# Two one-column operations of the last MLP go from VectorE to GpSimd, and two steps of the pipeline move

### Which function is being tuned?

```python
h = layernorm(x, ln1_g, ln1_b)
h = bitlinear(h, w1, b1)            # 256 -> 1024
h = jax.nn.gelu(h, approximate=False)
h = layernorm(h, ln2_g, ln2_b)
h = bitlinear(h, w2, b2)            # 1024 -> 256
x = x + h

def act_quant_fake(x):              # per token, inside bitlinear
    scale = 127.0 / jnp.clip(jnp.max(jnp.abs(x), axis=-1, keepdims=True), 1e-05)
    return jnp.clip(jnp.round(x * scale), -128.0, 127.0) / scale
```

### What was edited?

GpSimd makes the unit and its reciprocal (by a power of -1) in place of VectorE, in its step behind the rounding of a tile of x and ahead of the diagonal. VectorE adds the second product to x one step later, and TensorE makes this product one step later, behind the first product. `hn` has three buffers in place of two and `sc` four.

```diff
@@ -56,6 +56,7 @@
 READY = 2
 XT = T - 10
 OFFSETS = (0, TB, 2 * TB, XT, T)
+HSETS, SSETS = 3, 4
 MLP_ROWS = ("g1", "c1", "b1", "g2", "c2", "b2")
 EPS = 1e-5
 NEG = -1e9
@@ -1940,13 +1941,14 @@
         ha, sa, dg = sb["ha"], sb["sa"], sb["dg"]
         last = slice(T - ST, T)
         vr, powers = sbt("var", [P, ST]), sbt("powers", [P, ST])
+        minus = sbt("minus", [P, 1])
         own = range(XT, T)
         qat = [sb["qat_first"], sbt("qat_second", [P, 2, G, P], BF16)]
         ge = [sbt(f"ge{i}", [P, HID]) for i in range(2)]
-        hn = [sbt(f"hn{i}", [P, HID]) for i in range(2)]
+        hn = [sbt(f"hn{i}", [P, HID]) for i in range(HSETS)]
         sq = sbt("sq", [P, HID])
         se = [sbt(f"se{i}", [P, 8]) for i in range(2)]
-        sc = [sbt(f"sc{i}", [P, 8]) for i in range(2)]
+        sc = [sbt(f"sc{i}", [P, 8]) for i in range(SSETS)]
         qct = [sbt(f"qct{i}", [P, KH, P], BF16) for i in range(2)]
         pU = [sb["pS"][:, 2 * i:2 * i + 2, :].rearrange("p b n -> p (b n)") for i in range(2)]
         pC = pst("pC", [P, HID])
@@ -1957,8 +1959,9 @@
         LEAD = 6
         tile = lambda t: sb["x"][:, t, :]
         col = lambda s, n: s[:, n:n + 1]
-        def run(step):
-            for t in range(-LEAD, T):
+
+        def run(step, lag=0):
+            for t in range(-LEAD, T + lag):
                 step(t, t % 2, lambda k: 0 <= t + k < T)
 
         @block.sync
@@ -1971,7 +1974,8 @@
         @block.gpsimd
         def _(pool):
             pool.memset(powers[:], -0.5).then_inc(half_ok, 1)
-            pool.wait_ge(half_ok, 1)
+            pool.memset(minus[:], -1.0).then_inc(half_ok, 1)
+            pool.wait_ge(half_ok, 2)
             open_norm(pool, sb, last, vr[:], factor_step, ("rs_x", "nm_x"))
             close_norm(pool, sb, last, vr[:], powers[:], 0, factor_step, ("rs_x", "nm_x"))
 
@@ -1993,6 +1997,17 @@
                 pool.tensor_scalar(col(se[u], 3), col(se[u], 2), 1.0 / HID ** 3, EPS, ALU.mult, ALU.add).then_inc(var_ok, 1)
                 pool.wait_ge(var_ok, t + 1)
                 pool.tensor_tensor(col(se[u], 4), col(se[u], 3), powers[:, 0:1], ALU.pow).then_inc(rooted, 1)
+
+            def unit_h(t):
+                own = sc[t % SSETS]
+                pool.wait_ge(hmax_ok, t + 1)
+                pool.tensor_scalar(col(own, 1), col(own, 0), sb["clip"][:, 1:2], 1.0 / 127.0, ALU.max,
+                                   ALU.mult).then_inc(hs1_ok, 1)
+
+            def inverse_h(t):
+                own = sc[t % SSETS]
+                pool.wait_ge(hs1_ok, t + 1)
+                pool.tensor_tensor(col(own, 2), col(own, 1), minus[:], ALU.pow).then_inc(hs_ok, 1)
 
             def step(t, u, has):
                 if has(3):
@@ -2003,6 +2018,9 @@
                     root(t + 3, 1 - u)
                 if has(7) and t + 7 >= QUAD:
                     rounded(t + 7)
+                if has(2):
+                    unit_h(t + 2)
+                    inverse_h(t + 2)
                 if has(6) and t + 6 >= READY:
                     turned_scale(t + 6)
                 n = (t + 5) // 2
@@ -2052,7 +2070,7 @@
                 pe.wait_ge(qh_ok, t + 1)
                 count(pe, qct_sb, t)
                 for k in range(KH):
-                    mm = pe.transpose(pC[:, k * P:(k + 1) * P], hn[u][:, k * P:(k + 1) * P], sb["ident"][:])
+                    mm = pe.transpose(pC[:, k * P:(k + 1) * P], hn[t % HSETS][:, k * P:(k + 1) * P], sb["ident"][:])
                 mm.then_inc(qct_ps, 1)
 
             def down(t, u):
@@ -2067,14 +2085,12 @@
                     turn_h(t + 1, 1 - u)
                 if has(4) and t > -4:
                     up(t + 4, u)
-                if t == -1:
-                    down(0, 0)
+                if has(0):
+                    down(t, u)
                 if has(5) and t > -5:
                     if (t + 5) % 2 == 0:
                         turn_x((t + 5) // 2)
                     offset(t + 5, 1 - u)
-                if has(1) and t > -1:
-                    down(t + 1, 1 - u)
 
             run(step)
 
@@ -2090,7 +2106,8 @@
 
             def h_rounded(t, u):
                 act.wait_ge(hs_ok, t + 1)
-                act.activation(hn[u][:], hn[u][:], ACT.Copy, bias=MAGIC, scale=col(sc[u], 2)).then_inc(qh_ok, 1)
+                own = hn[t % HSETS][:]
+                act.activation(own, own, ACT.Copy, bias=MAGIC, scale=col(sc[t % SSETS], 2)).then_inc(qh_ok, 1)
 
             def squares(t, u):
                 act.wait_ge(gelu_ok, t + 1)
@@ -2135,35 +2152,28 @@
             def centre(t, u):
 
                 dve.wait_ge(mean_ok, t + 1)
-                count(dve, qct_ps, t - 1)
-                dve.scalar_tensor_tensor(hn[u][:], ge[u][:], col(se[u], 1), sb["g2"][:],
+                count(dve, qct_ps, t + 1 - HSETS)
+                dve.scalar_tensor_tensor(hn[t % HSETS][:], ge[u][:], col(se[u], 1), sb["g2"][:],
                                          ALU.add, ALU.mult).then_inc(centred, 1)
 
             def scale(t, u):
 
                 dve.wait_ge(rooted, t + 1)
                 dve.wait_ge(centred, t + 1)
-                dve.scalar_tensor_tensor(hn[u][:], hn[u][:], col(se[u], 4), sb["c2"][:],
+                own = hn[t % HSETS][:]
+                dve.scalar_tensor_tensor(own, own, col(se[u], 4), sb["c2"][:],
                                          ALU.mult, ALU.add).then_inc(affine, 1)
 
-            def largest_h(t, u):
+            def largest_h(t):
                 dve.wait_ge(affine, t + 1)
-                dve.tensor_reduce(col(sc[u], 0), hn[u][:], AX.X, ALU.max, apply_absolute_value=True).then_inc(hmax_ok, 1)
-
-            def unit_h(t, u):
-                dve.wait_ge(hmax_ok, t + 1)
-                dve.tensor_scalar(col(sc[u], 1), col(sc[u], 0), sb["clip"][:, 1:2], 1.0 / 127.0, ALU.max,
-                                  ALU.mult).then_inc(hs1_ok, 1)
-
-            def inverse_h(t, u):
-                dve.wait_ge(hs1_ok, t + 1)
-                dve.reciprocal(col(sc[u], 2), col(sc[u], 1)).then_inc(hs_ok, 1)
-
-            def result(t, u):
+                dve.tensor_reduce(col(sc[t % SSETS], 0), hn[t % HSETS][:], AX.X, ALU.max,
+                                  apply_absolute_value=True).then_inc(hmax_ok, 1)
+
+            def result(t):
                 dve.wait_ge(down_ps, t + 1)
                 if t in OFFSETS:
                     dve.wait_ge(sb["biased"][OFFSETS.index(t)], 16)
-                dve.scalar_tensor_tensor(tile(t), pY[:, 0:D], col(sc[u], 1), tile(t), ALU.mult, ALU.add).then_inc(y_ok, 1)
+                dve.scalar_tensor_tensor(tile(t), pY[:, 0:D], col(sc[t % SSETS], 1), tile(t), ALU.mult, ALU.add).then_inc(y_ok, 1)
 
             def units(t):
 
@@ -2182,18 +2192,16 @@
                     inverse_x(dve, sb, slice(q * QUAD, (q + 1) * QUAD), x_inverse)
 
             def step(t, u, has):
-                if has(0):
-                    result(t, u)
+                if has(-1):
+                    result(t - 1)
                 units(t)
                 if has(2):
                     scale(t + 2, u)
-                    largest_h(t + 2, u)
-                    unit_h(t + 2, u)
-                    inverse_h(t + 2, u)
+                    largest_h(t + 2)
                 if has(3):
                     centre(t + 3, 1 - u)
 
-            run(step)
+            run(step, 1)
 
 
 def build(nc, dram):
```

### Where does the old version spend its time?

The page is one execution under the profiler, slowest core; times in us unless marked ns, Lnnn a source line. Parts: engine busy times, 40 slices in busy tenths (PEclk is TensorE's granted clock), DMA queues, the critical chain, the costliest instruction groups (busy, mean ns, idle before and its releaser), DMA issues. The chain is left out here.

```text
span 925.7 us, 24179 instructions
## 1 busy us (share of the span) xinstructions
PE 813.8 (88%) x9224; PEld 675.8 (73%) x9224; DVE 721.7 (78%) x1407; ACT 629.0 (68%) x1170; POOL 578.7 (63%) x666
## 2 busy tenths in 40 slices
PE   5699999999689877888977779999998879999996
PEld 5588888887577766888877768888887745555564
DVE  3599998887666665666655479899899969999996
ACT  2488888877444423656654148988787769999995
POOL 2354878755246453255655398879998878777551
PEclk9699999999999999999989859999999999999997
DMA  8500111000012126455543476600300220004000
GB/s 265 106 3 3 48 47 37 2 2 2 31 67 92 73 80 206 126 151 169 156 142 101 140 269 93 93 2 3 44 6 7 43 35 22 25 30 80 30 29 28
DMA packets 48480, 66.88 MB, mean 72 GB/s; under 512 B 10096, under 2 KB 36336, under 8 KB 48368
## 3 DMA queue, kind: packets, MB, share of 16 engines
q1 hardware_dynamic: 31520, 36.97, 13.6%
q0 software_dynamic: 15232, 27.80, 12.0%
q10 hardware_dynamic: 1616, 0.58, 0.3%
HBM read 35.04 MB, written 26.10 MB: 66 GB/s over the span
## 5 line engine op out<-in xcount | busy, mean ns | idle before, releaser
L568 POOL TENSOR_TENSOR sm_a<-sm_a,mx_a 128x1232 f32<-128x1232 f32 x64 | 144.0, 2250 | 86.5 <-DVE mx_a L968 86.3
L1261 POOL DMA_INDIRECT mixed<-rep,qidx_f x80 | 79.6, 995 | 82.1 <-DVE rep L1861 58.4
L735 PE MATMUL pT_a<-ident,pr_a 128*128 128x128 f32 x640 | 92.8, 277 | 1.1 <-ACT pr_a L869 1.1
L968 DVE TENSOR_REDUCE mx_a<-sm_a 128x16 f32<-128x1232 f32 x64 | 91.9, 1436 | 2.2
L869 ACT ACTIVATE pr_a<-sm_a 128x1232 f32<-128x1232 f32 x64 | 79.1, 1235 | 12.0 <-POOL sm_a L568 12.0
L735 PEld LDWEIGHTS pT_a<-ident,pr_a 128*128 128x128 f32 x640 | 75.7, 144 | 2.9 <-ACT pr_a L869 1.9
L759 PE MATMUL pA_a<-aw,ot_a 128*128 128x256 f32 x256 | 66.2, 381 | 0.9 <-DVE x L986 0.9
L2040 PE MATMUL pS<-b,dg 128*128 128x512 f32 x124 | 60.0, 607 | 4.3 <-PEq L446 4.0
L1255 POOL DMA_INDIRECT slots<-sx,idx_f x32 | 31.8, 994 | 42.6 <-DVE idx_f L1713 34.1
L961 DVE TENSOR_TENSOR sm_a<-pS_a,mask 128x1232 f32<-128x1232 f32 x32 | 46.1, 1440 | 13.3 <-PE pS_a L721 10.7
L750 PE MATMUL pO_a<-rep,V 128*32 128x128 f32 x1024 | 52.2, 276 | 1.6 <-DVE ot_a L981 1.6
(11 more groups left out here) (376 smaller groups left out, 2672.7 us busy)
## 6 DMA issues: line engine op xcount, KB each, us to landing
sx<-slots SPq DMA_DIRECT2D x40, 272.0 KB
x<-x_in SPq DMA_DIRECT2D x4, 1024.0 KB, 11.1
x<-mixed POOLq DMA_DIRECT2D x4, 1024.0 KB, 10.2
out_x<-x SPq DMA_DIRECT2D x32, 128.0 KB, 1.7
rep<-gu_in SPq DMA_DIRECT2D x10, 256.0 KB, 2.8
slots<-zeros_f SPq DMA_DIRECT2D x9, 272.0 KB
aw<-aw_in SPq DMA_DIRECT2D x2, 1024.0 KB, 6.9
ha<-mixed SPq DMA_DIRECT2D x2, 1024.0 KB, 7.9
```

Of the source, the lines that this page charges most:

```text
L568: pool.tensor_tensor(heads, heads, mx[u][:].rearrange("p (h a) -> p h a", a=1).broadcast_to([P, HEADS, SK]), ALU.subtract).then_inc(shifte ...
L735: mm = pe.transpose(pT[:, (J * t + j) % 2, (n % 4) * P:(n % 4 + 1) * P], pr[u][:, g, c * P:(c + 1) * P], sb["ident"][:])
L968: dve.tensor_reduce(mx[u][:], sm[u][:].rearrange("p (h k) -> p h k", k=SK), AX.X, ALU.max).then_inc(maxed, 1)
L1261: pool.indirect_dma_start(dram["mixed"][:], bass.IndirectOffsetOnAxis(qidx[:, at:at + 1], 0), ys[q % 2][:, j, :], None).then_inc(out_moved ...
```

### How long did it take before?

| | |
|---|---|
| time, median of 3 runs | 930.07 us (926.87 to 932.77) |
| the profiled execution | 927.42 us, its span 925.7 us |
| granted TensorE clock, mean of the span | 0.95 |
| busy share of the span | PE 88%, DVE 78%, ACT 68%, GpSimd 63% |
| VectorE's result, line 2166, from 770 to 910 us | waited 4.4 us for the second product |
| inverse root on GpSimd, line 1995, from 790 to 900 us | 22 times, mean 567 ns |
| largest magnitude, line 2151 | 32 times, median 1220 ns, first at 761.7 us, last at 915.2 us |

### What did the forecast say?

It took a ring through ScalarE's squares, GpSimd's queue and ScalarE's rounding as the bound: 4.6 us plus a 1 us stall, 0.65 more a step over about 29 steps; 930 + 19 - 1 = 948 us, range 924 to 962.

### Faster or slower?

Run time went up by 3.8%.

The changed kernel takes 964.54 us (median of 10 runs, 957.71 to 973.39); the kernel before took 929.01 us in the same series (10 runs, 924.83 to 936.85). The ratio is 1.0377, with a 95% interval of 1.0336 to 1.0419: slower by 35 us. 948 us was forecast, with a range that ended at 962.

What follows compares the result with a forecast made beforehand.

Steps and rivals of the forecast that it cites:

- hardly more than 8 us could be won: In the MLP, ScalarE waits for VectorE only 5.8 us in 140, so about 8 us is all that can be won.
- The move's own saving on VectorE: In the MLP, unit and reciprocal (0.21 + 0.16 us) and small gaps leave VectorE, about 0.4 us a step.
- the result one step later removes VectorE's wait for the second product: On VectorE in the MLP, making the result one step later takes away this wait, 4.4 us in all.
- GpSimd stalls behind VectorE's centring and scaling: GpSimd slows beside VectorE's long two-operand instructions: negated mean 1.13 us against 0.22, row scaling 1.70 against a 732 ns median.
- it is the unit that stalls, behind the centring: VectorE centres at once behind the maximum, so GpSimd's unit starts just behind a 1.40 us instruction and stalls.
- The stall of about 1 us a step: One GpSimd stall of about 1 us in each MLP step lengthens the 4.6 us ring to 5.6.
- the sum for the ring: Squares 1.31, root 0.80, rounding 0.48, unit and reciprocal 0.80, ScalarE's rounding 1.04, waits about 0.2: 4.6 us a step.
- The ends: Outside the about 29 full steps of the MLP, 1 us less than before.
- 0.65 us more a step: The MLP step at 5.6 us exceeds the present one by 0.65, over about 29 full steps 19 us.

### Why was the prediction right in its direction and wrong in its size?

The main cause: GpSimd stalls behind VectorE's two long instructions, and the move puts its unit and reciprocal, with the root and the rounding of a tile of x that stand ahead of them, into a ring that sets the step. In this ring GpSimd waits for ScalarE's squares, makes root, rounding, unit and reciprocal, and ScalarE rounds its tile and makes the next squares. Without a stall a turn of it took 4.83 us, no more than the old step of 4.95; the stalls in it added 27.5 us over 30 turns. The step grew from 4.95 to 6.00 us over 31 steps: 32.4 of the 35.5 us by which the two profiled spans differ. With the two operations back on VectorE and all the rest of the change kept, the kernel took 930.8 us against 931.5 before; with nothing but the move it took 960.5 us. The forecast was 948 us, with a range up to 962, and 964.5 us were measured.

- That hardly more than 8 us could be won was argued from ScalarE's short wait for VectorE, 5.8 us in 140. With all the change but the move the ratio was 0.9979 (0.9918 to 1.0039), a gain too small to measure, while the profiled steps were 4.4 us shorter in all. Nothing here contradicts it. The move's own saving on VectorE was never seen, as GpSimd's loss buried it.
- That the result one step later removes VectorE's wait for the second product, 4.4 us, did not hold for the changed kernel. With all the change but the move, 4.1 us were left, though in two waits only; in the changed kernel the wait grew to 38.3 us, since TensorE stands behind the tile that ScalarE rounds late.
- That GpSimd stalls behind VectorE's centring and scaling was right, and was read from the trace before: a 0.22 us mean took 1.13 us. The Trainium skill, SBUF — State Buffer, section "SBUF: two separate sides", says that a VectorE operation with two SBUF inputs and a GpSimd operation that reads SBUF share a port pair, which the one that starts first holds for its whole length. The traces agree. In the ten of them, from 765 us on, each of the 297 GpSimd instructions that started 0.06 to 0.35 us behind the start of a centring or scaling took at least 0.8 us over its shortest time and ended behind it, and none of the 170 that started 0.03 to 0.3 us ahead of one and were still running did. None of 531 that started beside the maximum alone, and none of 133 beside VectorE's result, which reads one input from PSUM, stalled either.
- That it is the unit that stalls, behind the centring, was right only at times. In the changed kernel the variance (13.0 us above its shortest durations, summed), the reciprocal, the unit and the rounding took turns. With VectorE's result moved between the maximum and the centring the unit no longer stalled, but the rounding did, because root releases the scaling just ahead of it: the ratio stayed at 1.033.
- The stall of about 1 us a step was right as a mean (27.5 us in 30 turns, 0.92 a turn), but it did not fall once a turn: in the first half of the stage turns without a stall took 4.83 us, with one 5.4 to 5.7, with two 6.7 to 6.8.
- The step that failed is the sum for the ring, in two of its terms: "ring of 4.6 us a step even without a stall. One stall of about 1 us a step makes it 5.6". First, the turn without a stall is 4.83 us. From the root's start to the rounding's it is 0.93 us where 0.80 was counted, and unit, reciprocal and the hand-over to ScalarE are 1.00 where 0.80 was counted: the unit takes 0.30 us on GpSimd and not 0.2, and each hand-over between its operations about 0.1. Over 31 steps this is some 7 us. Second, the clock was put at nothing. In the second half of the stage, where steps of 5 and over 8 us alternate, TensorE waits so long for the rounded tile that its granted clock falls to the lower level five times between 863 and 922 us (mean 0.66 in one 5 us stretch). Five turns without any stall took 6.41 to 6.67 us there in place of 4.83, since ScalarE waited for TensorE's slower products: 8.9 us, an estimate. The ends, forecast at 1 us less, came to 3.2 us more. So the forecast of 0.65 us more a step met a measured 1.05.
- That the clock costs this much is read from the changed kernel's turns and not shown by a run. A kernel that kept TensorE busy held the clock at 1.00 and had no step over 6.64 us behind 870 us, but its added products filled TensorE (20 of 20 us) and it took 968.3 us. With the move alone the clock stayed at 1.00 from 790 to 930 us and the time was still 960.5 us, with one stall in nearly every turn. So the clock isn't needed for most of the loss.
- Left out was the load itself. When GpSimd made both values a second time, for nobody, the kernel still took 950.4 us against 931.5 (ratio 1.0197), GpSimd being busy 18.7 of 20 us, with about 2.2 us of stalls in a step of 5.87. So about half of the loss needs no path through GpSimd to ScalarE's rounding. The queue's order decides much of the rest: with the unit ahead of the root the ratio was 1.0226, against 1.0377 for the change.
- How much would come back without stalls stays open. With VectorE's centring ahead of its scaling GpSimd's stalls in the stage fell to 3.2 us, and the kernel still took 958.8 us (ratio 1.0306), since the new order made VectorE and GpSimd wait for each other in another ring of 6.21 us.

### What carries over to other kernels?

Before work is given to GpSimd, add up its step with one stalled operation for each long two-input instruction of VectorE in the step: where GpSimd made the two values for nobody, its queue was 5.87 us, and about 3.7 without the two stalls. Then follow the new value through the receiving engine's queue, as what stands ahead of it there (root and rounding here) joins its path. Compare turns of the ring within one trace: here those with none, one and two stalls, and those at the lower clock, gave the price of each. In two of the three reordered kernels that were aimed at a stall, it appeared at another operation of the ring, since the release of the long instruction is itself part of the ring; look at the sum of the starts over one turn, not at the one stalled row.

### What did the runs show of the hardware?

- The sharing goes both ways. A scaling of VectorE whose record starts at 837.96 us, 0.04 us ahead of a row shift of GpSimd, took 1.85 us in place of 1.28, while the shift took its usual 0.72.
- Which of the two stalls hangs on the order of their starts. In the ten traces GpSimd stalled wherever its record starts 0.06 to 0.75 us behind that of a centring or scaling, and nowhere where it starts 0.03 to 0.3 us ahead of it. Closer than that the records don't tell: of the 47 GpSimd instructions that started from 0.03 us ahead to 0.045 us behind, 13 stalled. A diagonal that started 0.22 us behind a scaling (849.20 against 848.98 us in the changed kernel) took 1.28 us, and 0.37 in the open.
- On one column GpSimd's power of -1 takes 0.56 us and its unit 0.30 us, where VectorE's reciprocal took 0.16 and its unit 0.21 us. On GpSimd the two take 0.49 us longer even without a stall.
